# Linear attention inside a token-mixing tower: second batch normed and transposed ahead of the first chunks, and the two low-rank gate weights multiplied once on the chip

## The chip, the cores and the metric

One core of one Trainium2 chip runs the whole program. The metric is the device time of one execution in microseconds (us); before, the median of 3 runs is 814.39 us (812.89 to 815.2).

## What is computed

Token embeddings (4 sequences of 512 tokens, width 256) go through three blocks, each with a residual: a gated linear attention, a softmax attention, and a mixture of 8 experts. The change touches the first alone:

```python
q, k, v = x @ Wq, x @ Wk, x @ Wv          # x is the layernorm of h; 16 heads, 8 and 16 wide
gk = log_sigmoid(x @ Wgk1 @ Wgk2 + bgk2) / 16    # Wgk1 256x16, Wgk2 16x128
def step(h, inp):
    qt, kt, vt, gt = inp
    h = h * exp(gt)[..., None] + kt[..., None] * vt[..., None, :]
    return h, einsum('bhk,bhkv->bhv', qt * scale, h)
g = x @ Wg
o = o * rsqrt(mean(o * o) + 1e-5) * gnw * (g * sigmoid(g))
h = h + o.reshape(B, T, 256) @ Wo
```

## The kernel before, in words

Each stage is a block of per-engine programs written out by hand: an engine works through its own queue in order and waits on semaphores. A stage ends when all its engines are through. linear_attention (L156) is the first, and softmax attention, routing and experts follow. B = 4 batches (sequences), TT = 4 tiles or chunks of 128 tokens in each, KC = 2 halves of the width.

Per batch b the steps are: POOL adds the token bias to the gathered rows (add_bias, L237; batch 0's is on DVE); DVE takes mean and variance (moments, L648, bn_stats at L656); POOL makes 1/sigma with a power (deviations, L243, the power is L248); DVE norms into xn (layernorm, L667, work at L673); PE transposes xn (transposes, L425, L433), ScalarE copies it out of PSUM to xT (x_out, L293, L299). Then PE multiplies xT by the first gate weight (gate_low, L441, the matmul is L438 with 16 columns), ScalarE copies 16 rows out (low_rank, L301), PE multiplies by the second (gate_up, L446, L448), and DVE adds the bias (gate_bias, L676, L678). ScalarE makes the log-sigmoid (L305), DVE the sums of the decay (decay_sums, L680: L684, L685, L688), ScalarE the exponentials (L312), DVE scales queries and keys (queries_and_keys, L695, L701 to L716) and spreads them over heads (queries_by_head, L718, L721); POOL makes the carried queries (carried_queries, L250: L258 and L259). Values (L463), output gates (gates, L474, then tanh, L328, and gate, L728) and keys_up (L485, transposes of keys) stand beside these.

Per chunk t of a batch: PE makes the scores (L495, L506), DVE masks them (masked, L734, L740), PE weighs the values (weighted, L521, L534), and outer (L512, L519), own_state (L743) and carried (L539) bring the state along.

Each engine has a loop over passes p = 0 to 3: chunks of batch p, with the preparation of batch p + 1 and the closing of batch p - 1 between them, and at its end the norm and transposes of batch p + 2. In pass 0 the preparation of batch 1 starts from its moments; it is written out under `if not post` on each engine. xn, xT, mv, zb, e1, e_in are single buffers, and so are PSUM banks 6 and 7, used by transposes and most products.

Besides this, ScalarE (high_half, L339, two activations L344 and L348) and POOL (low_half, L231, L235) split the experts' raw weights into two float16 halves: low_half(n) waits for high_half(n), and the second activation of high_half(n) for low_half(n - 1). Four such pairs are done per pass. POOL's queue in pass p is add_bias(p+2), low_half(4p), low_half(4p+1), deviations(p+2), carried_queries(p+1), low_half(4p+2), low_half(4p+3).

SP fetches all weights ahead of the stage, in the first block (L2031 to L2045), and POOL issues the gathers of token rows: four tiles in the first block, twelve at the start of the stage (L263). Each engine but SP starts the stage with a wait for the constants.

## Time and profile before

| what | value |
|---|---|
| median of 3 runs | 814.39 us |
| profiled execution | 814.09 us |
| its span, first to last instruction | 812.3 us |
| mean granted TensorE clock | 0.912 |
| PE / DVE / ACT / POOL busy | 79% / 56% / 43% / 46% |
| linear attention | up to 204.7 us of the span |

PE is TensorE, DVE VectorE, ACT ScalarE, POOL GpSimd, SP SyncE. A line of the timeline has the start, the length, engine and line of the kernel, the operation with its output and input, the number of merged instructions, and in brackets how long the engine had been idle and who released it. PEclk is the granted clock, where 1.00 is 2.4 GHz and 0.50 is 1.2 GHz. In the first 34 us the profile has no record of the clock and prints 1.00; the length of the matmuls tells it there.

### The profile page before, as it was taken

What the parts mean: (1) busy time and instruction counts of PE and PEld (TensorE: products, weight loads), DVE (VectorE), ACT (ScalarE), POOL (GpSimd) and SP (SyncE); (2) the same over time, 40 slices, a digit from 0 to 9 for tenths busy, and PEclk for the clock granted to TensorE, in tenths of its full rate; (3) what the DMA queues carried; (4) which work ended last, traced back from release to release, by engine and by line L of the source; (5) the groups of instructions that cost most, each with busy time, mean ns of one, the idle gap of its engine ahead of it and who ended that gap; (6) DMA issues with size and microseconds to landing.
All of it is one profiled execution on the core that took longest, in us unless ns stands there. A gap on an engine that the chain in (4) does not pass through costs nothing. (4 is left out here: it accounts for less than half of the span.)

```text
span 812.3 us, 15852 instructions
## 1 busy us (share of the span) xinstructions
PE 639.3 (79%) x5567; PEld 417.5 (51%) x5568; DVE 458.7 (56%) x855; ACT 350.8 (43%) x652; POOL 376.0 (46%) x420
## 2 busy tenths in 40 slices
PE   0868999985657778878878776007999999999995
PEld 0333564654334444535545435004777777777774
DVE  2375796874585576487484422892444444444442
ACT  0424666454226646547565552552333333333331
POOL 2612421230580754836639200473555556555552
PEclk9996999997877998999998968557999999999999
DMA  7900000000210020021001112540222222222222
GB/s 197 352 1 1 1 2 1 2 1 1 71 44 29 2 73 1 2 85 47 2 23 58 27 52 91 95 139 27 40 39 48 42 39 39 41 49 39 39 39 27
DMA packets 32610, 38.81 MB, mean 48 GB/s; under 512 B 8256, under 2 KB 26448, under 8 KB 32560
## 3 DMA queue, kind: packets, MB, share of 16 engines
q1 hardware_dynamic: 23056, 25.78, 10.5%
q0 software_dynamic: 9504, 12.35, 8.8%
q8 instruction: 33, 0.54, 0.3%
q14 instruction: 17, 0.14, 0.1%
HBM read 28.59 MB, written 9.45 MB: 47 GB/s over the span
## 5 line engine op out<-in xcount | busy, mean ns | idle before, releaser
L1830 PE MATMUL psum<-w_gate_up,scratch 128*128 x936 | 147.7, 315 | 1.1 <-DVE scratch L1880 1.0
L1432 DVE TENSOR_REDUCE scratch<-psum 128x2 f16<-128x768 f32 (+3 forms) x88 | 93.8, 1125 | 42.7 <-PE psum L1183 42.5
L1830 PEld LDWEIGHTS psum<-w_gate_up,scratch 128*128 128x128 f16 x936 | 91.0, 98 | 48.8 <-issue 3.0
L1045 ACT ACTIVATE scratch<-psum 128x1024 f32<-128x1024 f32 (+1 forms) x96 | 85.1, 887 | 40.5 <-PE psum L1210 40.3
L1808 PE MATMUL psum<-scratch 128*128 x663 | 78.9, 273 | 2.2 <-DVE scratch L1908 2.2
L1761 POOL DMA_INDIRECT scratch<-weights,pick x39 | 37.0, 950 | 86.9 <-DVE scratch L1890 86.3
L1899 DVE SCALAR_TENSOR_TENSOR scratch<-psum,scratch 128x352 f32<-128x352 f32 x78 | 40.9, 524 | 64.2 <-ACT scratch L1863 64.2
L1863 ACT ACTIVATE scratch<-psum 128x352 f32<-128x352 f32 x78 | 36.1, 463 | 90.9 <-PE psum L1830 90.9
L1785 POOL DMA_INDIRECT out_y<-scratch,target x39 | 63.2, 1621 | 17.8 <-issue 11.3
L1808 PEld LDWEIGHTS psum<-scratch 128*128 128x128 f16 x663 | 64.8, 98 | 9.7 <-issue 2.5
L929 POOL TENSOR_TENSOR scratch<-scratch 128x256 f32<-128x256 f32 x32 | 23.2, 724 | 96.6 <-DVE scratch L1422 96.6
L1202 PE MATMUL psum<-scratch 64*128 64x512 f16 (+3 forms) x256 | 37.2, 332 | 31.1 <-ACT scratch L1045 28.0
L1871 ACT ACTIVATE scratch<-psum 128x640 f16<-128x640 f32 x39 | 27.4, 703 | 77.0 <-PE psum L1841 77.0
L235 POOL TENSOR_TENSOR w_gate_up<-w_gate_up 128x704 f16<-128x704 f32 x16 | 25.6, 1597 | 63.9 <-ACT w_gate_up L348 63.9
L1906 DVE TENSOR_TENSOR scratch<-psum,scratch 128x640 f16<-128x640 f32 x39 | 32.1, 824 | 38.5 <-ACT scratch L1872 38.5
L1224 PE MATMUL psum<-scratch 128*32 128x256 f32 (+3 forms) x512 | 49.9, 488 | 0.0
L1756 POOL DMA_INDIRECT scratch<-tokens,source x39 | 38.5, 988 | 18.9 <-issue 11.3
L1176 PE MATMUL psum<-scratch 64*128 64x128 f16 (+3 forms) x256 | 32.2, 309 | 15.1 <-DVE scratch L1432 15.1
L1145 PE MATMUL psum<-scratch 128*128 128x384 f16 x192 | 40.2, 355 | 4.4 <-DVE scratch L1407 2.9
L438 PE MATMUL psum<-scratch,n 128*128 128x512 f32 (+1 forms) x80 | 41.4, 660 | 2.5 <-ACT scratch L299 2.5
L740 DVE TENSOR_TENSOR scratch<-psum,const 128x512 f32<-128x512 f32 x64 | 39.6, 681 | 5.6 <-PE psum L506 5.4
L1029 ACT ACTIVATE scratch<-psum 128x512 f16<-128x512 f16 x64 | 34.9, 603 | 16.5 <-PE psum L1158 16.1
(222 smaller groups left out, 1232.0 us busy)
## 6 DMA issues: line engine op xcount, KB each, us to landing
w_gate_up<-in_wg SPq DMA_DIRECT2D x16, 352.0 KB, 9.9
w_gate_up<-in_wu SPq DMA_DIRECT2D x16, 352.0 KB, 4.1
n<-in_wd SPq DMA_DIRECT2D x40, 128.0 KB, 2.3
tokens<-n SPq DMA_DIRECT2D x4, 512.0 KB, 3.8
out_y<-h SPq DMA_DIRECT2D x4, 512.0 KB, 4.7
n<-in_wd SPq DMA_DIRECT2D x16, 64.0 KB, 2.4
scratch<-tokens,source POOLq DMA_INDIRECT x39, 2.8
scratch<-weights,pick POOLq DMA_INDIRECT x39, 2.3
```

Of the source, the lines that this page charges most:

```text
L438: m = eng.matmul(ps[0:n, bank(at, b), :], w[:, k, :], xT[:, k, :], start=k == 0, stop=k == KC - 1)
L740: eng.tensor_tensor(att[:, g, :, :], ps[:, g, :].rearrange("p (j n) -> p j n", j=HPG), spread(c("upto"), 1, HPG), ALU.mult).then_inc(sem[" ...
L1045: eng.activation(pT[:, g // 2 % 2, 2 * i:2 * i + 2, 0:w], ps[:, slot:slot + 2, 0:w], ACT.Exp)\
L1145: m = eng.matmul(ps[:, project_bank(v, t), 0:3 * UH * HD], n1T[:, k, i, t * P:(t + 1) * P], w[:, k, j, :, v % 2, :], start=k == 0 and i == ...
L1202: eng.matmul(ps[:, bank + r, at:at + T - kt * P], kT[half_rows(r), u % 2, a, kt * P:(kt + 1) * P], qT[half_rows(r), u % 2, a, kt * P:T], s ...
L1224: m = eng.matmul(ps[32 * j:32 * j + 32, OUT, kt * P:T], va[:, u % 3, kt, h * (HD + 1):h * (HD + 1) + 32], pT[:, level % 2, j, at:at + T - ...
L1432: eng.tensor_reduce(mxn[:, :, a0:a0 + n, t], of_heads, AX.X, ALU.max, negate=True).then_inc(sem["mx"], 1)
L1756: eng.indirect_dma_start(out=xin[:, j % 2, :], out_offset=None, in_=s.tokens, in_offset=bass.IndirectOffsetOnAxis(ap=s.source[:, j:j + 1], ...
L1785: eng.indirect_dma_start(out=s.out, out_offset=bass.IndirectOffsetOnAxis(ap=s.target[:, j:j + 1], axis=0), in_=y[:, j % 2, :], in_offset=N ...
L1808: m = eng.matmul(ps[:, 7, 0:D], hT[:, a, q, :], s.wd[:, bass.ds(e * len(HC) + q, 1), b, :].rearrange("p a n -> p (a n)"), start=q == 0 and ...
L1830: m = eng.matmul(ps[:, 2 * u + which, 0:HH], xT[:, r, a, k, :], w[:, bass.ds(e * KC + k, 1), b, u * HH:(u + 1) * HH] .rearrange("p a n -> ...
L1899: eng.scalar_tensor_tensor(half, ps[:, 2 * u + 1, 0:HH], 1 / W_SCALE, half, ALU.mult, ALU.mult)\
```

## The change

The two gate weights are transposed and multiplied on the chip once, ahead of everything else of the stage, into wgk (256 x 128, held as two 128 x 128 tiles). PE uses banks 0 and 1 for it, ScalarE copies twice (gate_weights on both engines). gate_low, low_rank and gate_up are replaced by one decay_gate per batch, a product of xT with wgk. The two weights are fetched earlier and have their own semaphore.

The moments, norm and transposes of batch 1 leave pass 0: DVE has moments(1) behind decay_sums(0) and layernorm(1) behind gate(0, 1); PE has transposes(1) ahead of scores(0, 0), with keys_up(0) behind; ScalarE has x_out(1) ahead of keys_out(0); POOL has deviations(1) ahead of carried_queries(0). All passes have the same order now. On DVE gate_bias stands right behind masked(p, 0). On ScalarE high_half(4p) stands behind log_squares and high_half(4p+1) behind values_out.

```diff
--- before.py
+++ after.py
@@ -162,7 +162,8 @@
     ar, more = Arena(s.scratch, s.scratch_words), Arena(s.late_slots, X * KC * HID)
     xn = ar.take(TT, D)
     xT = ar.take(KC, T)
-    z1T = ar.take(T)
+    low = ar.take(KC * P)
+    wgk = ar.take(KC, P)
     zb = ar.take(T)
     e1 = ar.take(T)
     ls = ar.take(T)
@@ -196,10 +197,10 @@
 
 
     bank = lambda name, b: (BANKS_0 if b == 0 else BANKS)[name]
-    BANKS = dict(T0=6, T1=7, z1=7, gk=7, q=7, k=6, v01=7, v23=6, g0=7, g1=6, ksT=6)
-    BANKS_0 = dict(T0=6, T1=7, z1=7, gk=7, q=2, k=3, v01=0, v23=1, g0=4, g1=5, ksT=6)
+    BANKS = dict(T0=6, T1=7, gk=7, q=7, k=6, v01=7, v23=6, g0=7, g1=6, ksT=6)
+    BANKS_0 = dict(T0=6, T1=7, gk=7, q=2, k=3, v01=0, v23=1, g0=4, g1=5, ksT=6)
     SP, MSQ, Y, Y_LAST = 6, (7, 6), (7, 6), (4, 5)
@@ -262,8 +263,8 @@
         deviations(0)
         s.gather_tokens(eng, range(TT, NT))
         add_bias(1)
+        deviations(1)
         carried_queries(0)
-        deviations(1)
         for p in range(B):
             if p + 2 < B:
                 add_bias(p + 2)
@@ -298,9 +299,11 @@
                     eng.wait_ge(sem["gp"], b * KC)
                 eng.activation(xT[:, k, :], ps[:, bank(f"T{k}", b), :], ACT.Copy).then_inc(sem["xT"], 1)
 
-        def low_rank(b):
-            eng.wait_ge(sem["z1p"], b + 1)
-            eng.activation(z1T[0:LOW, :], ps[0:LOW, bank("z1", b), :], ACT.Copy).then_inc(sem["z1"], 1)
+        def gate_weights():
+            eng.wait_ge(sem["lowp"], 1)
+            eng.activation(low[0:LOW, :], ps[0:LOW, 0, 0:KC * P], ACT.Copy).then_inc(sem["low"], 1)
+            eng.wait_ge(sem["wgkp"], 1)
+            eng.activation(wgk, ps[:, 1, 0:KC * P].rearrange("p (k n) -> p k n", k=KC), ACT.Copy).then_inc(sem["wgk"], 1)
 
         def log_sigmoid(b):
 
@@ -373,30 +376,23 @@
                 eng.wait_ge(sem["ln"], b * KC + k + 1)
                 eng.activation(ogT[:, k, :], ogT[:, k, :], ACT.Exp, scale=-0.5).then_inc(sem["rinv"], 1)
 
+        gate_weights()
         x_out(0)
-        low_rank(0)
         log_sigmoid(0)
         values_out(0, 0)
         exponentials(0)
         values_out(0, 1)
         tanh(0, 0)
         tanh(0, 1)
+        x_out(1)
         keys_out(0)
         for p in range(B):
             pre, post, two = p + 1 < B, p > 0, p + 2 < B
-            if not post:
-                high_half(0)
-                high_half(1)
-                x_out(1)
-            if pre:
-                low_rank(p + 1)
-            if post:
-                high_half(4 * p)
             if pre:
                 log_sigmoid(p + 1)
             if post:
                 log_squares(p - 1)
-                high_half(4 * p + 1)
+            high_half(4 * p)
             if pre:
                 exponentials(p + 1)
             if post:
@@ -404,6 +400,7 @@
             if pre:
                 values_out(p + 1, 0)
                 values_out(p + 1, 1)
+            high_half(4 * p + 1)
             high_half(4 * p + 2)
             results_out(p)
             high_half(4 * p + 3)
@@ -423,8 +420,8 @@
         eng.wait_ge(s.const_in, 32)
 
         def transposes(b, k):
-            if b == 1 and k == 0:
-                eng.wait_ge(sem["st"], TT - 1)
+            if b == 1 and k == 1:
+                eng.wait_ge(sem["zb"], 1)
             if b >= 2:
                 eng.wait_ge(sem["sg"], (b - 1) * KC + 2 - k)
             for t in range(TT):
@@ -438,15 +435,24 @@
                 m = eng.matmul(ps[0:n, bank(at, b), :], w[:, k, :], xT[:, k, :], start=k == 0, stop=k == KC - 1)
             m.then_inc(sem[name], 1)
 
-        def gate_low(b):
-            eng.wait_ge(s.gla_w_in, s.gla_w_n)
+        def gate_weights():
+
+            eng.wait_ge(s.low_in, 32)
+            for k in range(KC):
+                m = eng.transpose(ps[0:LOW, 0, k * P:(k + 1) * P], s.wgk1[:, k, :], c("ident"))
+            m.then_inc(sem["lowp"], 1)
+            eng.wait_ge(sem["low"], 1)
+            for k in range(KC):
+                m = eng.matmul(ps[:, 1, k * P:(k + 1) * P], low[0:LOW, k * P:(k + 1) * P], s.wgk2[0:LOW, :],
+                               start=True, stop=True)
+            m.then_inc(sem["wgkp"], 1)
+
+        def decay_gate(b):
+            if b == 0:
+                eng.wait_ge(s.gla_w_in, s.gla_w_n)
+                eng.wait_ge(sem["wgk"], 1)
             eng.wait_ge(sem["xT"], (b + 1) * KC)
-            project(b, "z1", s.wgk1, LOW, "z1p")
-
-        def gate_up(b):
-            eng.wait_ge(sem["z1"], b + 1)
-            eng.matmul(ps[:, bank("gk", b), :], s.wgk2[0:LOW, :], z1T[0:LOW, :], start=True, stop=True)\
-               .then_inc(sem["gkp"], 1)
+            project(b, "gk", wgk, P, "gkp")
 
         def queries(b):
             if b == 1:
@@ -456,6 +462,8 @@
             project(b, "q", s.gwq, P, "qp")
 
         def keys(b):
+            if b == 1:
+                eng.wait_ge(sem["st"], TT - 1)
             if b >= 2:
                 eng.wait_ge(sem["ln"], (b - 1) * KC)
             project(b, "k", s.gwk, P, "kp")
@@ -484,7 +492,7 @@
 
         def keys_up(b):
             eng.wait_ge(sem["kst"], b + 1)
-            if b and b + 1 < B:
+            if b + 1 < B:
                 eng.wait_ge(sem["xT"], (b + 2) * KC)
             if b + 1 == B:
                 eng.wait_ge(sem["sg"], B * KC)
@@ -571,26 +579,26 @@
                                    s.gwo[:, k, :], start=k == 0, stop=k == KC - 1)
             m.then_inc(sem["yp"], 1)
 
+        gate_weights()
         transposes(0, 1)
         transposes(0, 0)
-        gate_low(0)
-        gate_up(0)
+        decay_gate(0)
         queries(0)
         keys(0)
         values(0, 0)
         values(0, 1)
         gates(0, 0)
         gates(0, 1)
+        transposes(1, 1)
+        transposes(1, 0)
+        scores(0, 0)
         keys_up(0)
-        scores(0, 0)
         for p in range(B):
             pre, post, two = p + 1 < B, p > 0, p + 2 < B
-            if pre and post:
-                gate_low(p + 1)
+            if pre:
+                decay_gate(p + 1)
             outer(p, 0)
             weighted(p, 0)
-            if pre and post:
-                gate_up(p + 1)
             outer(p, 1)
             scores(p, 1)
             outer(p, 2)
@@ -600,20 +608,12 @@
             weighted(p, 1)
             scores(p, 2)
             carried(p, 1)
-            if not post:
-                transposes(1, 1)
-                transposes(1, 0)
-                gate_low(1)
-                gate_up(1)
-            elif pre:
+            if pre:
                 queries(p + 1)
                 keys(p + 1)
             weighted(p, 2)
             scores(p, 3)
             carried(p, 2)
-            if not post:
-                queries(1)
-                keys(1)
             if pre:
                 values(p + 1, 0)
                 values(p + 1, 1)
@@ -790,32 +790,26 @@
         layernorm(0)
         gate_bias(0)
         decay_sums(0)
+        moments(1)
         queries_and_keys(0)
         queries_by_head(0)
         gate(0, 0)
         gate(0, 1)
+        layernorm(1)
         for p in range(B):
             pre, post, two = p + 1 < B, p > 0, p + 2 < B
             masked(p, 0)
+            if pre:
+                gate_bias(p + 1)
             own_state(p, 0)
-            if pre and post:
-                gate_bias(p + 1)
             own_state(p, 1)
             own_state(p, 2)
             masked(p, 1)
-            if not post:
-                moments(1)
-                layernorm(1)
-                masked(0, 2)
-                gate_bias(1)
-            if two and not post:
-                moments(2)
             if pre:
                 decay_sums(p + 1)
-            if two and post:
+            if two:
                 moments(p + 2)
-            if post:
-                masked(p, 2)
+            masked(p, 2)
             if pre:
                 queries_and_keys(p + 1)
             else:
@@ -1983,7 +1977,8 @@
         s.gnw_t = sb("gnw", [P, 1]); s.gnw_half = s.gnw_t[:, :]
         s.ids_in, s.const_in, s.gla_w_in, s.vec_in = sem("ids_in"), sem("const_in"), sem("gla_w_in"), sem("vec_in")
         s.rows_in = [sem(f"rows_in{b}") for b in range(B)]
-        s.gla_w_n, s.vec_n = 16 * 7, 16 * 3 + 1
+        s.gla_w_n, s.vec_n = 16 * 5, 16 * 3 + 1
+        s.low_in = sem("low_in")
         s.quad = sb("quad", [P, T])
         table_views(s.quad, CONST_LATE)
         s.late_in, s.const_late = sem("late_in"), a["const_late"]
@@ -2032,12 +2027,12 @@
             def _(eng):
                 eng.dma_start(s.ids[:, :], a["ids"]).then_inc(s.ids_in, 16)
                 eng.dma_start(const[:, :], a["const"]).then_inc(s.const_in, 16)
+                eng.dma_start(s.wgk1[:, :, :], kc("Wgk1")).then_inc(s.low_in, 16)
+                eng.dma_start(s.wgk2[0:LOW, :], a["Wgk2"]).then_inc(s.low_in, 16)
                 eng.dma_start(s.gnw_half, a["gnw"]).then_inc(s.vec_in, 16)
                 eng.dma_start(s.tok_bias, a["tok_bias"].partition_broadcast(P)).then_inc(s.vec_in, 16)
                 eng.dma_start(s.bgk2, a["bgk2"]).then_inc(s.vec_in, 16)
                 eng.dma_start(const_first, a["const_first"]).then_inc(s.const_in, 16)
-                eng.dma_start(s.wgk1[:, :, :], kc("Wgk1")).then_inc(s.gla_w_in, 16)
-                eng.dma_start(s.wgk2[0:LOW, :], a["Wgk2"]).then_inc(s.gla_w_in, 16)
                 eng.dma_start(s.gwq[:, :, :], kc("Wq")).then_inc(s.gla_w_in, 16)
                 eng.dma_start(s.gwk[:, :, :], kc("Wk")).then_inc(s.gla_w_in, 16)
                 eng.dma_start(s.wvg[:, :, 0:D], kc("Wv")).then_inc(s.gla_w_in, 16)
```

## Rows read from the trace of the kernel before

**Rows 1.** Page, part 4: the chain that ended last, by engine.
```profile
PE 30%; DMA 1%; issue 0%; POOL 0%; DVE 0%; ACT 0%; POOLq 0%; SPq 0%
```

**Rows 2.** Busy time by stretch: us, busy us (count) by engine, PEclk, DMA, GB/s.
```profile
92.90:130.00 37.10, 35.01 (x284) 20.86 (x281) 30.18 (x57) 21.15 (x34) 11.99 (x10) 1.00 0.01 1
```

**Rows 3.** Timeline, opening: start us, us, engine, line, tiles, count, [idle before, releaser].
```profile
20.29 1.56 DVE L673 TENSOR_SCALAR scratch<-h,scratch 128x256 f32<-128x256 f32 x4 [1.70 <-POOL scratch L248]
...
22.47 1.28 ACT L299 ACT_TABLE_LOAD   x1 [22.47 <-PE psum L433]
...
24.99 3.57 PE L438 MATMUL psum<-scratch,n 128*16 128x512 f32 x4 [1.76 <-ACT scratch L299]
...
29.24 2.07 PE L448 MATMUL psum<-scratch,n 16*128 16x512 f32 x2 [0.68 <-ACT scratch L303]
...
31.35 0.75 DVE L678 TENSOR_SCALAR scratch<-psum,bgk 128x512 f32<-128x512 f32 x1 [9.50 <-PE psum L448]
```

**Rows 4.** Timeline, opening, up to the first chunk of batch 0.
```profile
35.24 2.36 POOL L241 TENSOR_TENSOR h<-h,n 128x1024 f32<-128x1024 f32 x1
...
35.48 2.68 DVE L684 SCALAR_TENSOR_TENSOR scratch<-scratch 128x512 f32<-128x512 f32 x1 [3.38 <-ACT scratch L310]
...
41.40 0.69 DVE L701 SCALAR_TENSOR_TENSOR scratch<-psum,scratch 128x512 f32<-128x512 f32 x1 [1.26 <-ACT scratch L317]
...
44.24 1.67 DVE L721 TENSOR_SCALAR w_gate_up<-scratch,n 128x512 f32<-128x512 f32 x4
...
45.97 1.15 PE L506 MATMUL psum<-w_gate_up 32*128 32x256 f32 x16 [1.23 <-DVE w_gate_up L721]
...
47.13 2.48 DVE L740 TENSOR_TENSOR scratch<-psum,const 128x512 f32<-128x512 f32 x4
```

**Rows 5.** Timeline, pass 0: second batch normed, transposed, projected.
```profile
55.96 1.39 DVE L656 BATCH_NORM_STATS2 scratch<-h 128x6 f32<-128x256 f32 x4
...
59.44 4.44 DVE L673 TENSOR_SCALAR scratch<-h,scratch 128x256 f32<-128x256 f32 x4 [1.67 <-POOL scratch L248]
...
66.04 3.57 PE L438 MATMUL psum<-scratch,n 128*16 128x512 f32 x4 [0.78 <-ACT scratch L299]
...
72.40 0.75 DVE L678 TENSOR_SCALAR scratch<-psum,bgk 128x512 f32<-128x512 f32 x1 [6.13 <-PE psum L448]
```

**Rows 6.** Busy time by stretch, around two stops of PE.
```profile
58.40:61.70 3.30, 0.04 (x1) 0.00 (x0) 2.26 (x2) 0.00 (x0) 3.30 (x3) 1.00 0.00 0
61.70:75.30 13.60, 11.03 (x58) 4.84 (x62) 7.01 (x17) 4.64 (x7) 3.16 (x4) 0.50 0.01 1
...
181.40:184.50 3.10, 0.70 (x6) 0.51 (x4) 3.03 (x4) 0.00 (x0) 0.68 (x1) 1.00 0.00 0
184.50:187.90 3.40, 3.10 (x7) 2.52 (x8) 0.24 (x1) 2.55 (x4) 0.41 (x1) 0.51 0.00 0
```

**Rows 7.** Timeline, pass 1, from its first chunk to the decay sums.
```profile
92.96 2.48 DVE L740 TENSOR_TENSOR scratch<-psum,const 128x512 f32<-128x512 f32 x4 [1.80 <-PE psum L506]
...
96.83 1.12 PE L448 MATMUL psum<-scratch,n 16*128 16x512 f32 x2
...
103.65 0.68 DVE L684 SCALAR_TENSOR_TENSOR scratch<-scratch 128x512 f32<-128x512 f32 x1
```

**Rows 8.** Timeline, what ACT and POOL have queued between the values and tanh.
```profile
42.64 0.62 POOL L259 TENSOR_TENSOR scratch<-scratch 128x256 f32<-128x256 f32 x1
...
58.18 1.05 POOL L248 TENSOR_TENSOR scratch<-scratch,const 128x4 f32<-128x4 f32 x1
...
86.78 1.55 POOL L235 TENSOR_TENSOR w_gate_up<-w_gate_up 128x704 f16<-128x704 f32 x1 [5.20 <-ACT w_gate_up L348]
...
88.42 0.79 ACT L348 ACTIVATE w_gate_up<-w_gate_up 128x704 f16<-128x704 f32 x1
...
117.52 0.66 ACT L325 ACTIVATE w_gate_up<-psum 128x256 f32<-128x256 f32 x2 [1.07 <-PE psum L470]
...
125.16 0.60 ACT L332 ACTIVATE scratch<-psum 128x512 f32<-128x512 f32 x1 [2.85 <-PE psum L438]
```

More of the change, by code:

```diff
@@ L198, in linear_attention @@
     bank = lambda name, b: (BANKS_0 if b == 0 else BANKS)[name]
-    BANKS = dict(T0=6, T1=7, z1=7, gk=7, q=7, k=6, v01=7, v23=6, g0=7, g1=6, ksT=6)
-    BANKS_0 = dict(T0=6, T1=7, z1=7, gk=7, q=2, k=3, v01=0, v23=1, g0=4, g1=5, ksT=6)
+    BANKS = dict(T0=6, T1=7, gk=7, q=7, k=6, v01=7, v23=6, g0=7, g1=6, ksT=6)
+    BANKS_0 = dict(T0=6, T1=7, gk=7, q=2, k=3, v01=0, v23=1, g0=4, g1=5, ksT=6)
     SP, MSQ, Y, Y_LAST = 6, (7, 6), (7, 6), (4, 5)
-    names = ["h", "mv", "rstd", "xn", "xTp", "xT", "z1p", "z1", "gkp", "qp", "kp", "vp", "v", "gp", "th", "sg",
+    names = ["h", "mv", "rstd", "xn", "xTp", "xT", "lowp", "low", "wgkp", "wgk", "gkp", "qp", "kp", "vp", "v", "gp", "th", "sg",
              "zb", "lsig", "ls", "dout", "exps", "qd", "kst", "qx", "qi", "ksTp", "ksT", "ap", "att", "used", "sp", "st",
```

## The prediction, made before the changed kernel was run

> **What bounds the kernel now.** I read the chain that ended last first [rows 1]. It runs back through TensorE for 30% of the span and stays within the experts at the end, so it says nothing of linear attention, which ends at 204.7 us. The diff touches this stage only, and the stages are divided by barriers, so I forecast the end of the stage and carry every later microsecond over unchanged. The second view is the busy time by stretch. Pass 1 of the stage is dense: PE is busy for 35.0 of 37.1 us and DVE for 30.2 [rows 2]. Two other stretches aren't. In the opening everything waits in one chain: norm, transposes, low-rank gate, its copy, second gate matmul, bias, log-sigmoid [rows 3, 4]. In pass 0 the second batch goes through the same chain in the middle of the chunks: moments at 55.96, norm at 59.44, low-rank matmul at 66.04, bias only at 72.40 [rows 5]. There PE stops after 58.4, and the granted clock is 0.50, the 1.2 GHz level, from 61.7 to 75.3 [rows 6]. That stretch is the prize. I mark passes by the start of masked(p, 0) on DVE: 47.13 for pass 0 and 92.96 for pass 1 [rows 4, 7], so pass 0 takes 45.8 us.
>
> **The gate weights.** Ahead of the first transposes PE gets two transposes and two small products, and ScalarE two copies. PE has nothing before 20.3 and ScalarE nothing before 22.47 [rows 3], and the two weights are fetched first, so I price this at nothing; the cover is the wait for the gathered rows, and without it it would be about 3 us, an estimate from a table load and two short copies. It also draws the 1.28 us table load out from between the transposes and their copies [rows 3]. The transposes themselves end a little later than the load starts, so I take 0.9 of it: the first product starts at 24.1. The four low-rank matmul instructions (3.57 us) become four that are as long with 128 columns of weights. The copy and the second product (up to 31.31) go, so that the gate bias starts at 27.7, not 31.35: 3.7 us earlier [rows 3].
>
> **The opening.** This gain is mostly eaten. DVE does the decay sums by 34.5 (they start 4.1 us after the bias [rows 3, 4], and POOL isn't in their way now), and then comes moments(1). It waits for add_bias(1) on POOL, which is queued behind twelve gathers and ends at 37.60 [rows 4], whatever the gate does. Queued behind that wait on DVE are queries_and_keys(0) and all else. From the start of moments to the start of POOL's power is 2.2 us, of which 0.3 is a POOL instruction [rows 5, 8]. So queries_and_keys(0) starts at 39.5, not 41.40, and its 2.84 us [rows 4] bring it to 42.3. On POOL deviations(1) takes until 40.9 (2.2 and 1.05), carried_queries(0) about 1.1, the second half of it 0.62 [rows 8]. Then add_bias(2), before held back to 59.2, runs at once, at 42.1 to 44.5. It meets queries_by_head(0), 42.3 to 44.0 if alone.
>
> What such a meeting costs is in the rows: L684 beside POOL's L241 took 2.68 and ended 0.56 after it, where alone it takes 0.68 [rows 4, 7]; the four L673 took 4.44 beside POOL, 1.56 alone [rows 3, 5]. So the later starts are held to POOL's end: queries_by_head(0) ends at 46.2 (bounds: 44.0 if they pass each other, 46.7). I take 46.2, as both rows show a full block.
>
> On this the Trainium skill (SBUF — State Buffer, "SBUF: two separate sides") says that VectorE in a two-port mode, or with two SBUF inputs, and GpSimd take their shared ports as an exclusive lock for a whole instruction. The trace agrees, with the 2.68 us above. If they shared bandwidth instead, the meeting would cost some 1 us less in the sum.
>
> Then the two gates (1.2 us, from 45.91 to 47.13 [rows 4]) and the moved layernorm(1), 47.4 to 48.9, beside nothing on POOL. PE's transposes(1) and only then scores(0, 0) are queued: **the first chunk waits for the second batch now.** From the start of layernorm to the end of transposes I take 3.1 us: before the first copy of transposed data could begin 2.2 us after the norm's start [rows 3], and four more transposes follow. So scores(0, 0) starts at 50.5 instead of 45.97. PE has had no work from about 39, when the gates' products end, to 48. The two stops of rows 6 (0.04 of 3.3 us busy, and 0.70 of 3.1) were both followed by a clock of 0.50, so I count the scores at 1.2 GHz: about 2.2 instead of 1.15 us, and masked(0, 0) starts at 52.5. **Opening: 5.4 us lost** (bounds: 2 and 7).
>
> **Pass 0.** After the stop that ended at 184.5 PE was back at full clock after 3.4 us of 3.1 busy [rows 6]; I take 3.1 us of dense work, that is up to 53.6, then full clock. Scores to 52.7, the three transposes of keys_up at half clock to 53.7, the gate product of batch 1 (half of 3.57) and its sums ready at 55.6. From there I use pass 1 as it is. There outer(1, 0) starts at 95.2 and masked(1, 1) ends at 103.65; gate_up sits in between on the path with 1.05 us (1.12 busy [rows 7]), as DVE's bias and own_state(1, 1) wait for it. So 8.5 less 1.05: masked(0, 1) ends at 63.1. From 103.65 to the end of values_out(2) at 118.2 [rows 7, 8] it is 14.5 us. Of these 1.1 is one more meeting with POOL at L688, which falls away, as low_half(0) comes earlier: 76.5. The norm and the transposes, the whole chain of rows 5, aren't in it any more.
>
> **The end of a pass gets a new queue.** On ScalarE high_half(4p+1) now stands behind values_out, so ahead of tanh there are three halves instead of two. And POOL has deviations(p+2) and carried_queries(p+1) behind low_half(4p+1), so the layernorm of the batch after next, and low_half(4p+2), wait for it, and high_half(4p+3) for that, and tanh for that. Priced by rows 8: high_half(1) 1.6 (two of 0.79), low_half(1) 1.6, deviations(2) 1.4, carried_queries(1) 1.15, low_half(2) 1.6, the last copy of high_half(3) 0.8, sum 8.2: tanh(1, 0) at 84.8. In pass 1 of the kernel before the same distance, 118.2 to 125.16, is 7.0, and ScalarE stood idle for 2.85 of it, waiting for PE [rows 8]. In pass 0 PE is done with the gates' products at 81.5, so this queue, not PE, is last. Two tanh and a gate bring 86.8. PE has stopped from 81.5 to 86, so by rows 6 the clock is low again: transposes 1.1, scores 2.0, and masked(1, 0) starts at 89.9. It was 92.96: **opening and pass 0 together gain 3.1 us.** The layernorm of batch 2 is under this queue and costs nothing by itself; without that cover it would be its 1.4 us.
>
> **Passes 1 to 3.** Pass 1 loses gate_up from PE and DVE's waits: 1.05. Its start at 1.2 GHz makes the gate product late for DVE by 0.8, and the new queue, 8.2 against 7.0, with 1.3 us taken up because tanh(2, 0) and tanh(2, 1) were 1.7 us apart and may close up to 0.6, costs 0.3. Net 0. Pass 2 loses 1.05 and has no deviations in its queue: gain 1.05 (bounds 0 and 1.5). The copies of the low-rank result (0.6 us of ScalarE each) were beside other work: nothing. Pass 3 has only halves in another order: 0, at most 0.6 lost where POOL meets normalise(2).
>
> **Sum**: 5.4 lost in the opening, 8.5 gained in pass 0 (45.8 to 37.4), 0 in pass 1, 1.05 gained in pass 2. That is 4.1 us off the profiled execution's 814.09 (a span of 812.3 and 1.8 around it), which is 0.3 below the median of 814.39: **810.0 us**.
>
> **The rivals.**
> 1. The clock doesn't sink at the end of pass 0. For it: other short stops in pass 1 left it at 1.00 [rows 2]. Against: this stop is over 4 us. Transposes and scores 1.3 shorter, and 0.8 in pass 1: 807.9. Chance 0.12.
> 2. add_bias(2) doesn't meet queries_by_head(0), 2.2 us less in the opening: 807.8. Chance 0.12; it hangs on POOL's timing within 0.3 us.
> 3. The new queue isn't last at the end of pass 0 (the change does just what it means to do). Then PE's end at 81.5 leads by one tanh, gate, transposes and scores at full clock to 84.4, 5.5 less, and 0.8 in pass 1: 803.7. Chance 0.06.
> 4. The new queue is longer: each of layernorm's four steps stands between POOL's instructions, in passes 0 and 1. About 1.2 each: 812.4. Chance 0.15.
> 5. Slower: the clock stays low. After the stop at 58.4 it stayed at 0.50 for 13.6 us [rows 6]. If it does so after both new stops, that is 10.5 us more at half clock in each of passes 0 and 1, half of it on the path: 10.4 more, 820.4. Against it: PE's work was thin in that stretch and is dense here. It decides from 8 us of added low clock in all. Chance 0.08.
>
> **How the numbers follow.** My forecast has 0.47, with 808 to 812 as its own range. The range takes in rivals 1, 2 and 4 and the bound of a longer opening: 805.5 to 814.5, and leaves out rivals 3 and 5. A measurement of this kernel can tell about 0.3%, 2.4 us, from no change: faster is below 812.0. Rivals 1 to 3 and most of the forecast lie there (0.68); same gets the rest of it and rival 4 (0.24), slower rival 5 (0.08).
>
> **What would show it.** The start of masked(0, 0) near 52.5 and of masked(1, 0) near 90; an L721 step of queries_by_head(0) beside L241; the granted clock near 45 to 53 and 84 to 91; tanh(1, 0) released by a copy of high_half(3), not by PE; between masked(1, 0) and masked(2, 0) about 37 us, and the pass after it 1 us shorter than its 33.3. Wrong it would be if PE's work in pass 0 isn't paced like that of pass 1, or if the opening's POOL queue is shorter.

## The result, and the profile after

The changed kernel takes 805.83 us (median of 4, 805.48 to 806.05) against 814.8: a ratio of 0.9881, 95% interval 0.9833 to 0.9928. Run again it gave 0.9888 (0.9858 to 0.9918). The gain is 9.0 us, 1.2% of the whole; the forecast was 4.1 us (810.0), with 805.5 at the lower end of its range.

The profiled execution took 805.98 us with a span of 804.2. From its timeline, the opening, that is what stands in the place of [rows 3, 4]. The numbers of the lines are those of the changed kernel: L435 is the product of a batch with a weight, L430 the transposes, L514 the scores, L678 the gate bias, L684 the decay sums, L673 the norm, L731 the gate and L740 the mask on DVE, L242 the addition of the token bias on POOL.

```profile
13.79 1.28 ACT L304 ACT_TABLE_LOAD   x1 [13.79 <-PE psum L442]
...
16.76 0.38 ACT L306 ACTIVATE scratch<-psum 128x256 f32<-128x256 f32 x1 [1.31 <-PE psum L446]
...
24.51 3.75 PE L435 MATMUL psum<-scratch 128*128 128x512 f32 x4 [0.78 <-ACT scratch L300]
...
28.30 0.75 DVE L678 TENSOR_SCALAR scratch<-psum,bgk 128x512 f32<-128x512 f32 x1 [5.95 <-PE psum L435]
...
32.43 0.69 DVE L684 SCALAR_TENSOR_TENSOR scratch<-scratch 128x512 f32<-128x512 f32 x1 [3.38 <-ACT scratch L313]
...
36.40 2.38 POOL L242 TENSOR_TENSOR h<-h,n 128x1024 f32<-128x1024 f32 x1
...
38.81 1.41 DVE L656 BATCH_NORM_STATS2 scratch<-h 128x6 f32<-128x256 f32 x4 [3.70 <-POOL h L242]
...
43.13 2.52 POOL L242 TENSOR_TENSOR h<-h,n 128x1024 f32<-128x1024 f32 x1
...
43.37 2.30 DVE L716 TENSOR_TENSOR scratch<-scratch 128x4 f32<-128x4 f32 x1
...
49.05 2.21 PE L430 MATMUL psum<-const,scratch 128*128 128x128 f32 x8 [9.62 <-DVE scratch L673]
...
51.18 2.09 PE L514 MATMUL psum<-w_gate_up 32*128 32x256 f32 x16
...
53.29 1.89 DVE L740 TENSOR_TENSOR scratch<-psum,const 128x512 f32<-128x512 f32 x3 [3.42 <-PE psum L514]
```

The last copy of the gate weights (L306) ends at 17.1, ahead of the first norm at 20.8, so their product costs nothing. The bias comes 3.05 us earlier than in [rows 3], and the decay sums (L684) don't meet POOL's addition. Then moments(1) waits 3.70 us for POOL, an instruction that is four elements wide (L716, 0.16 us elsewhere in this trace) takes 2.30 us beside the second addition, and the first chunk starts at 53.3, not at 47.1. PE stood idle for 9.62 us. The end of pass 0 in the same view:

```profile
75.57 0.66 ACT L328 ACTIVATE w_gate_up<-psum 128x256 f32<-128x256 f32 x2 [1.07 <-PE psum L478]
...
79.61 1.04 POOL L249 TENSOR_TENSOR scratch<-scratch,const 128x4 f32<-128x4 f32 x1
...
80.85 2.88 DVE L673 TENSOR_SCALAR scratch<-h,scratch 128x256 f32<-128x256 f32 x4 [4.36 <-POOL scratch L249]
...
83.35 0.79 ACT L351 ACTIVATE w_gate_up<-w_gate_up 128x704 f16<-128x704 f32 x1 [1.49 <-POOL w_gate_up L236]
84.05 1.06 ACT L335 ACTIVATE scratch<-psum 128x512 f32<-128x512 f32 x2
...
85.40 1.97 PE L430 MATMUL psum<-const,scratch 128*128 128x128 f32 x8 [4.76 <-DVE scratch L731]
...
89.41 2.48 DVE L740 TENSOR_TENSOR scratch<-psum,const 128x512 f32<-128x512 f32 x4 [3.46 <-PE psum L514]
```

From the values (L328) on, this is the new queue: tanh (L335) stands behind the last copy of high_half(3) (L351), and that behind POOL's low_half (L236); PE stops for 4.76 us. The busy time by stretch, as in [rows 2, 6] (the engines in the order PE, weight loads of PE, DVE, ACT, POOL), shows both stops and the clock behind them:

```profile
39.50:48.90 9.40, 0.00 (x0) 0.00 (x0) 9.23 (x22) 0.56 (x1) 4.76 (x5) 0.71 0.01 5
43.50:53.70 10.20, 4.66 (x27) 3.20 (x28) 6.74 (x12) 1.20 (x2) 2.15 (x1) 0.50 0.00 1
80.70:85.40 4.70, 0.00 (x0) 0.00 (x0) 3.63 (x6) 3.21 (x6) 3.66 (x4) 0.90 0.01 2
84.40:91.30 6.90, 5.90 (x29) 4.17 (x30) 3.18 (x6) 3.44 (x7) 6.03 (x6) 0.51 0.00 1
```

Put side by side by the start of masked(p, 0), the start of softmax attention and that of routing (three profiles of each kernel):

| kernel | p=0 | p=1 | p=2 | p=3 | softmax starts | softmax takes | median |
|---|---|---|---|---|---|---|---|
| before | 47.13 | 92.96 | 129.99 | 163.34 | 204.96 | 303.3 | 814.8 |
| before, 2nd and 3rd | 46.78, 45.99 | 92.86, 92.83 | 129.91, 129.88 | 163.29, 163.25 | 205.53, 205.62 | 303.3, 303.3 | |
| changed | 53.29 | 89.41 | 126.02 | 158.51 | 200.32 | 300.2 | 805.8 |
| changed, 2nd and 3rd | 53.29, 53.24 | 90.01, 89.74 | 125.67, 126.56 | 158.17, 159.04 | 198.47, 200.95 | 300.3, 300.2 | |

By the means of three profiles the span is 9.2 us shorter: 5.5 in linear attention (205.4 less 199.9), 3.1 in softmax attention, whose code nobody touched, 0.4 in routing (43.3 less 42.9 us from its start to the experts' first matmul) and 0.3 in the experts. The last two are no steady gain: one profile of before had 42.9 us in routing as well.

### The profile page after: what moved, and what is told of

It is laid out like the page before. It is cut to its first block and busy times, and to the rows that moved or that the text cites. A ratio compares the mean times of both kernels' runs of the same rounds, so it can differ in the third digit from the quotient of the medians.

```text
span 804.2 us, 15844 instructions
## 1 busy us (share of the span) xinstructions
PE 629.3 (78%) x5565; PEld 419.1 (52%) x5566; DVE 457.0 (57%) x855; ACT 349.5 (43%) x650; POOL 376.7 (47%) x420
## 5 line engine op out<-in xcount | busy, mean ns | idle before, releaser
L1039 ACT ACTIVATE scratch<-psum 128x1024 f32<-128x1024 f32 (+1 forms) x96 | 85.1, 886 | 37.4 <-PE psum L1204 36.6
L1857 ACT ACTIVATE scratch<-psum 128x352 f32<-128x352 f32 x78 | 36.1, 463 | 91.1 <-PE psum L1824 91.1
L236 POOL TENSOR_TENSOR w_gate_up<-w_gate_up 128x704 f16<-128x704 f32 x16 | 26.0, 1623 | 99.0 <-ACT w_gate_up L351 99.0
L1218 PE MATMUL psum<-scratch 128*32 128x256 f32 (+3 forms) x512 | 48.0, 471 | 0.0
L740 DVE TENSOR_TENSOR scratch<-psum,const 128x512 f32<-128x512 f32 x64 | 39.7, 682 | 10.6 <-PE psum L514 10.5
L1139 PE MATMUL psum<-scratch 128*128 128x384 f16 x192 | 40.3, 356 | 4.4 <-DVE scratch L1401 2.9
L1884 DVE TENSOR_SCALAR scratch<-psum,scratch 128x256 f32<-128x256 f32 x39 | 18.9, 484 | 33.2 <-PE psum L1802 33.2
```

Of the source, the lines that this page charges most:

```text
L740: eng.tensor_tensor(att[:, g, :, :], ps[:, g, :].rearrange("p (j n) -> p j n", j=HPG), spread(c("upto"), 1, HPG), ALU.mult).then_inc(sem[" ...
L1039: eng.activation(pT[:, g // 2 % 2, 2 * i:2 * i + 2, 0:w], ps[:, slot:slot + 2, 0:w], ACT.Exp)\
L1139: m = eng.matmul(ps[:, project_bank(v, t), 0:3 * UH * HD], n1T[:, k, i, t * P:(t + 1) * P], w[:, k, j, :, v % 2, :], start=k == 0 and i == ...
L1218: m = eng.matmul(ps[32 * j:32 * j + 32, OUT, kt * P:T], va[:, u % 3, kt, h * (HD + 1):h * (HD + 1) + 32], pT[:, level % 2, j, at:at + T - ...
```

## The experiments

**One part at a time.** weights_only has the new functions in the order of before:

```diff
 # PE, pass 0, in the place of before
                 transposes(1, 1)
                 transposes(1, 0)
-                gate_low(1)
-                gate_up(1)
+                decay_gate(1)
```

> Only the product of the two gate weights, on the order of the kernel before. Theory (each queue in order, priced by rows): the first gate bias 3 us earlier and L684 no longer beside POOL's L241, so masked(0, 0) near 43.3, not 47.13; in pass 0 norm to bias 2.8 us shorter; 1 us less in each of passes 1 and 2. The stage ends 8 to 9 us earlier than in the kernel before, that is earlier than with the whole change (200.3): near 196.5. Rival (the move is where the gain comes from): the stage ends only 2 to 3 us earlier than before, near 202.

move_only keeps low rank and takes the new order:

```diff
+        transposes(1, 1)
+        transposes(1, 0)
         scores(0, 0)
         keys_up(0)
 ...
-            if pre and post:
+            if pre:
                 gate_low(p + 1)
```

> Only the move of batch 1's norm and transposes with the new order of the halves, low-rank product kept. Theory: moments(1) still waits for add_bias(1), L684 meets L241 again, masked(0, 0) near 55, and 1 to 2 us more than with the whole change in each of passes 0 to 2: the stage ends within 2 us of the kernel before's 204.7. Rival (the move is the gain): the stage ends near 202 or earlier.

halves_early is the changed kernel with two halves back in place:

```diff
+            high_half(4 * p)
             if pre:
                 log_sigmoid(p + 1)
             if post:
                 log_squares(p - 1)
-            high_half(4 * p)
+            high_half(4 * p + 1)
 ...
-            high_half(4 * p + 1)
```

> The changed kernel with high_half(4p) and high_half(4p+1) back ahead of log_sigmoid and exponentials. Theory (at the end of pass 0 the queue of ScalarE and POOL is last, with 4 us over PE): tanh(1, 0) is released by PE, masked(1, 0) starts 4.5 to 5.5 us earlier than 89.41, the granted clock stays at 1.00 there, and the stage ends 5 to 6.5 us earlier, near 194.5. Rival (PE's products of gates are last anyway): masked(1, 0) moves by under 1 us.

| kernel | p=0 | p=1 | softmax starts | softmax takes | median | ratio |
|---|---|---|---|---|---|---|
| weights_only | 43.39 | 86.66 | 196.13 | 302.9 | 805.65 | 0.991 (0.9877 to 0.9944) |
| move_only | 54.00 | 92.59 | 206.58 | 300.5 | 813.03 | 0.9991 (0.9969 to 1.0012) |
| halves_early | 53.36 | 83.80 | 193.34 | 300.2 | 799.08 | 0.9839 (0.9793 to 0.9885) |

In the stage, the weights alone gain 9.2 us on the mean of before and the move alone loses 1.2; the whole gains 5.5, less than the weights. The median of weights_only, 8.7 us under that of the kernel before in the same round (814.36), agrees with a gain in the stage alone. In the time of the whole program the weights alone are level with the whole change (805.65 against 805.83 and 805.43 us), as softmax attention keeps its longer time there. Both rivals that put the gain into the move fall. The opening of weights_only is the chain without its meeting (L691 are the decay sums there, L747 the mask):

```profile
32.48 0.69 DVE L691 SCALAR_TENSOR_TENSOR scratch<-scratch 128x512 f32<-128x512 f32 x1 [3.38 <-ACT scratch L313]
...
37.10 0.69 DVE L708 SCALAR_TENSOR_TENSOR scratch<-psum,scratch 128x512 f32<-128x512 f32 x1 [1.95 <-ACT scratch L320]
...
43.39 2.48 DVE L747 TENSOR_TENSOR scratch<-psum,const 128x512 f32<-128x512 f32 x4 [0.27 <-PE psum L516]
```

The decay sums take 0.69 us where [rows 4] has 2.68, as they start ahead of the addition at 36.4. And halves_early shows what the queue at the end of a pass costs. Its timeline and busy time there (L351 is again the last copy of high_half(3)):

```profile
79.41 0.79 ACT L351 ACTIVATE w_gate_up<-w_gate_up 128x704 f16<-128x704 f32 x1
80.10 1.17 ACT L335 ACTIVATE scratch<-psum 128x512 f32<-128x512 f32 x2
...
81.46 1.25 PE L430 MATMUL psum<-const,scratch 128*128 128x128 f32 x8 [0.82 <-DVE scratch L731]
...
80.70:85.40 4.70, 3.94 (x31) 2.53 (x32) 2.88 (x5) 3.74 (x7) 4.23 (x6) 1.00 0.01 2
```

PE stops 0.82 us instead of 4.76, the clock stays at 1.00, masked(1, 0) comes 5.6 us earlier, and the stage ends 7.0 earlier (6.6 by the mean of three). So the new place of the halves costs more than the move gains: with the halves ahead again the move is worth 2.8 us over weights_only (193.3 to 196.1). Each of the two is one profile, and the stage's end repeats only within 2.5 us; but the same 2.9 us stand at the start of each of passes 1 to 3, and the medians lie 6.6 us apart, of which softmax attention accounts for 2.7.

**The opening.** In halves_bias POOL's second addition waits:

```diff
+            if p + 2 < B and p:
+                add_bias(p + 2)
             low_half(4 * p)
+            if not p:
+                add_bias(2)
```

> As halves_early, and add_bias(2) on POOL behind low_half(0), so that it doesn't meet queries_by_head(0). Theory (a full block of DVE by POOL's 2.5 us addition): L716 takes 0.15, not 2.30 us, masked(0, 0) starts at 51.1, not 53.3, and the stage ends 2 us earlier than with halves_early, near 191.3, if nothing else meets the addition. Rival (the opening is held by the moments and the transposes, not by this meeting): masked(0, 0) moves by under 0.5 us.

On DVE in the opening:

```profile
43.33 0.15 DVE L718 TENSOR_TENSOR scratch<-scratch 128x4 f32<-128x4 f32 x1
43.52 1.67 DVE L723 TENSOR_SCALAR w_gate_up<-scratch,n 128x512 f32<-128x512 f32 x4
...
51.10 1.29 DVE L742 TENSOR_TENSOR scratch<-psum,const 128x512 f32<-128x512 f32 x2 [3.42 <-PE psum L516]
```

0.15 us instead of 2.30, and the chunk 2.26 us earlier than in halves_early: the block is shown, by its whole price. But only 0.65 us of it reach the stage's end (192.69), and masked(1, 0) is 0.6 earlier. Its median of 801.02 (ratio 0.9841, 0.9803 to 0.9879) isn't below that of halves_early, so my 2 us for the stage was wrong. The other 1.6 us are lost by 59 us, in two places. The clock is at 0.50 until 52.9, so the gate product of batch 1, which now starts at 51.71, takes 2.50 us (1.88 in halves_early, behind the end of the low clock), and the bias is only 1.5 us ahead. Then the moved addition meets another DVE instruction with two inputs in SBUF, L752, which takes 1.34 us (0.49 in halves_early):

```profile
51.71 2.50 PE L437 MATMUL psum<-scratch 128*128 128x512 f32 x4
...
55.51 2.35 POOL L242 TENSOR_TENSOR h<-h,n 128x1024 f32<-128x1024 f32 x1
...
56.80 1.34 DVE L752 SCALAR_TENSOR_TENSOR scratch<-scratch 128x256 f32<-128x256 f32 x1
```

best1 adds a new order in the opening:

```diff
-        moments(1)
         queries_and_keys(0)
+        moments(1)
 ...
-        deviations(1)
         carried_queries(0)
+        deviations(1)
 ...
+        scores(0, 0)
         transposes(1, 1)
         transposes(1, 0)
-        scores(0, 0)
```

> halves_bias, and in the opening queries_and_keys(0) ahead of moments(1) on DVE, carried_queries(0) ahead of deviations(1) on POOL, scores(0, 0) ahead of batch 1's transposes on PE. Theory (the first chunk waits for add_bias(1) and for the second batch, and needs neither): masked(0, 0) starts at 47, 6 us earlier than 53.3, the first bias of pass 0 (L678) 3 to 4 us earlier, and the stage ends near 189. Rival (the second batch's chain is on the path of pass 0 anyway, so that it is only put off): masked(0, 0) near 47, but the stage ends within 1 us of halves_bias.

masked(0, 0) started at 45.86, masked(1, 0) at 80.57, and the stage ended at 188.46: 4.2 us ahead of halves_bias. The rival (only put off) falls, if by less in the profiles that follow, where the same order ended the stage at 190.84 and 190.93. Its median was 798.95, ratio 0.9801 (0.9761 to 0.984), and softmax took 303.4.

> best1 unchanged, with more rounds. Theory: its stage ended at 188.5, 12 us before that of the changed kernel, but softmax attention had the longer 303.4 us in that profile, so its median of 799 is a high draw: 796 to 799 with more executions, and under 0.982 of the kernel before. Rival: it is no faster than halves_early's 799.1.

Again 800.02 (0.9834, 0.9792 to 0.9877), stage end 190.84, softmax 303.3. That is no better than halves_early, though its stage ends 2.5 to 5 us earlier. The softmax stage takes 3 us of it back, in both profiles.

**Behind the stage.** A fill of 128x1024 at the end of the stage (0.91 us in the trace, 1.1 with the gap before it) shifts all that follows:

```diff
         add_outputs(B - 1, 1)
+        for _ in range(1):
+            o.after(eng.memset(xn, 0.0))
```

> The changed kernel with one fill of 128x1024 at the end of the stage (about 1.2 us), so that all later stages start 1.2 us later. Two theories on the 3.6 us that the changed kernel gains behind the stage, where the kernel before had one more stretch of granted clock 0.50 (464.5 to 474.7): it hangs on where the later work falls on the clock's own steps, then the sum may move by anything from 1.2 to 4.8 us, and the stretches of 0.50 behind 430 us sit elsewhere; or it is fixed by the order of the work, then all of the later stages move by 1.2 us alone and the stretches with them.

> The kernel before with one fill of 1.2 us at the stage's end. Theory A (the stretches of 0.50 behind the stage are drawn in each execution): executions spread over 811 to 817 as those of the kernel before do, median 1.2 us higher. Theory B (they hang on when the stage ends): a shift of the whole by something other than 1.2 us, 2 us less or more.

after_pad1 took 809.02, 3.2 us more than the changed kernel and not 1.2: softmax began at 202.20 and took 301.6. before_pad1 took 815.87, 1.1 us more than before, and softmax 302.7. The kernels themselves again:

> The changed kernel once more, unchanged, with more rounds. Behind the stage its first profile had no stretch of 0.50 near 460 to 470, and 605.7 us lay between the stage's end and the whole time, where the kernel before and the one with the weights alone had 609. Theory A (drawn anew in each execution): some of the new executions lie 3 us higher, 808.5 to 809.5, and the mean gain over the kernel before comes down to 5 to 7 us. Theory B (fixed by the order of the work): all executions lie at 805.5 to 806.5.

> The kernel before, unchanged, profiled a second time. The measured gain is 9 us, of which the first pair of profiles puts 4.6 in the stage and 3.5 behind it. Theory A (the stretches of 0.50 fall anew in each execution, in the stage and behind it, and the first profile of before was one with an early end of the stage): the stage ends between 205 and 208, and softmax attention takes 300.3 or 303 us, either. Theory B (behind the stage the order of the work fixes it): 303 us in each profile of this kernel.

> As before_again, a third draw: theory A, the stage's end and the length of softmax attention differ from the first two; theory B, 303 us again.

> The changed kernel a third time. Theory A: the stage ends between 198 and 201, and softmax attention takes 300.3 or 303 us, either. Theory B: 300.3 us again.

Their profiles are in the first table. after_again gave a median of 805.43 us (804.06 to 807.88) and before_again 814.86 (811.98 to 816.8). So the stage's end is drawn anew, over 2.5 us in the changed kernel, but softmax attention isn't: 303.3 in three profiles of three before, 300.2 or 300.3 in three of three after. I had put "drawn in each execution" as theory A; it holds for linear attention, and theory B for what follows, as far as profiled executions tell.

Lined up by the start of softmax attention, instruction by instruction, the two kernels run alike (within 0.1 us) for 241 us. Then one instruction comes late. DVE in the kernel before, in the changed kernel, and in after_tiny1 (below):

```profile
446.21 0.26 DVE L1438 RECIPROCAL scratch<-psum 128x16 f32<-128x16 f32 x1 [0.44 <-PE psum L1234]
446.50 0.42 DVE L1443 TENSOR_TENSOR wqkv<-psum,scratch 128x256 f32<-128x256 f32 x1
```

```profile
441.62 0.26 DVE L1432 RECIPROCAL scratch<-psum 128x16 f32<-128x16 f32 x1 [0.44 <-PE psum L1228]
442.06 0.42 DVE L1437 TENSOR_TENSOR wqkv<-psum,scratch 128x256 f32<-128x256 f32 x1 [0.17 <-DVE scratch L1432]
```

```profile
442.20 0.26 DVE L1434 RECIPROCAL scratch<-psum 128x16 f32<-128x16 f32 x1 [0.44 <-PE psum L1230]
442.50 0.42 DVE L1439 TENSOR_TENSOR wqkv<-psum,scratch 128x256 f32<-128x256 f32 x1
```

The changed kernel has 0.44 us between the two starts, the others 0.29 and 0.30. From there on all of PE's work stands 0.14 us later in relation to the others (against after_tiny1, 0.04 us early turns into 0.10 late) until the clocks part. Some 15 us later PE's work is thin in both, and this is what the clock does, in the busy time by stretch of before and then of the changed kernel:

```profile
461.30:464.50 3.20, 1.53 (x23) 0.60 (x23) 0.69 (x1) 2.12 (x3) 0.00 (x0) 0.99 0.00 0
464.50:474.70 10.20, 8.06 (x63) 3.23 (x64) 0.87 (x3) 4.87 (x10) 0.00 (x0) 0.50 0.01 2
```

```profile
456.70:459.90 3.20, 1.67 (x22) 0.58 (x20) 0.69 (x1) 1.96 (x3) 0.00 (x0) 1.00 0.00 0
459.90:470.10 10.20, 6.25 (x80) 2.95 (x80) 1.91 (x3) 8.03 (x17) 1.17 (x2) 1.00 0.01 2
```

In before, where PE had been busy for 1.53 us just ahead of it, the clock went to 0.50 for 10.2 us; in the changed kernel, with 1.67 us in the same code, it stayed at 1.00. In that time 63 matmul instructions were done against 80: the 3 us. Of the 14 profiles taken up to here the pause of 0.14 us was in each of the six in which softmax took 300.2 to 300.5 and in none of the eight with 301.6 to 303.4. Counted in the trace, DVE has 357 instructions (waits with a record of their own among them) ahead of the softmax stage in the six, and 358 to 360 in the eight. Between before and the changed kernel it is one such wait of layernorm (for the semaphore rstd) that is gone; the working instructions are 241 in both. Three kernels change this number and leave the order of the work alone:

```diff
 # after_tiny1, in idle time of DVE
         decay_sums(0)
+        for _ in range(1):
+            o.after(eng.memset(stats[:, 0, 0:1], 0.0))
         moments(1)
 # before_merge and best1_merge
-        for b in range(2):
-            o.after(eng.memset(vz[:, b, :, :, 1:3, :], 0.0))
+        o.after(eng.memset(vz.rearrange("p b t j a d -> p (b t j) a d")[:, :, 1:3, :], 0.0))
```

> The changed kernel with one fill of a single column on DVE, in its idle time ahead of moments(1); everything of the stage stays in place. In the profiles so far the softmax stage takes 300.2 to 300.5 us where DVE's queue has 357 recorded instructions ahead of it (the changed kernel three times, move_only, halves_early, halves_bias), and 301.6 to 303.4 where it has 358 to 360. Theory B1 (the count of DVE's queue places a 0.14 us pause ahead of the scaling of the last heads, and that decides on one stretch of 0.50): the stage ends near 199 to 201 as before, the pause goes, softmax attention takes about 303 us, and the median rises by 2 to 3 us to 808. Rival: chance; 300.3 us again, median 805.6.

> The kernel before with the two fills of vz made one, so one or two instructions fewer on DVE, in its idle time. Theory B1: if the count ahead of the softmax stage is 357, softmax attention takes 300.3 us, not 303.3, and the median falls by 2 to 3 us, to 812, with nothing of linear attention changed. With another count the theory only says that the pause and the 3 us go together. Rival: no change, 814.5.

> best1 with the same merged fill. Theory B1: with 357 instructions softmax attention takes 300.3 us instead of 303.4, and the median falls from 799.5 to 796.5. Rival: no change.

| kernel | DVE instructions | pause | softmax starts | softmax takes | median | ratio |
|---|---|---|---|---|---|---|
| after_tiny1 | 359 | no | 200.86 | 303.0 | 808.75 | 0.9926 (0.9903 to 0.9949) |
| before_merge | 357 | yes | 205.63 | 303.9 | 813.58 | 0.9976 (0.9953 to 0.9999) |
| best1_merge | 357 | yes | 190.93 | 300.3 | 796.61 | 0.9788 (0.9751 to 0.9825) |

One fill of a single column (0.06 us, at 35.17) where DVE was idle costs the changed kernel 3 us, in a stretch that comes 425 us later, with the stage's end where it was:

```profile
460.50:470.70 10.20, 8.06 (x63) 3.23 (x64) 0.88 (x3) 4.87 (x10) 0.00 (x0) 0.50 0.01 2
```

One instruction fewer gives best1 the 3 us, and makes it the fastest kernel here. before_merge is the exception: the pause came, and with it the 0.14 us by which PE's work moved back against before_again, but the stretch of 0.50 came too (behind 1.53 us of PE work, as in before), and its executions lie between 807.6 and 817.9:

```profile
462.60:465.80 3.20, 1.53 (x23) 0.60 (x24) 0.69 (x1) 2.12 (x3) 0.00 (x0) 0.99 0.00 0
465.80:476.00 10.20, 8.07 (x63) 3.24 (x64) 0.88 (x3) 4.88 (x10) 0.00 (x0) 0.50 0.01 2
```

241 us into the stage its profile was already 0.48 us behind the first profile of before, as far as the second and third of before were (0.42 and 0.49); move_only, 0.37 behind, had the pause and was spared the stretch. So the pause isn't the only thing that sets where the work falls when the clock goes down, and it alone is not enough to save the stretch. That the count decides whether the pause stands at this place is shown by 17 profiles of 17, three of them of kernels that change little else. Why it does, no run here shows.

## Why the prediction was right or wrong

- **Gate weights at nothing, bias 3.7 us earlier**: the cover was there, and the size came out smaller. 3.05 in the first pair of profiles, of which 0.5 is lost because the stage began later (SP's first load of it at 12.92, not 12.43). That isn't the change's doing: in the second profile of before it is at 13.09. There and in the third the second gate product took 1.12 us, not 2.07, so by the means of three the bias is 2.7 us earlier (31.0 to 28.3).
- **moments(1) waits for POOL, the second addition blocks DVE by 2.2 us**: right, with 2.15 on L716, one instruction ahead of the one I named; halves_bias takes it away.
- **Opening 5.4 lost**: 6.2 in the first pair, 6.6 by the means. The scores at half clock took 2.09 us for 2.2. (The forecast's own terms give 52.7 for the first chunk, 50.5 and 2.2, not 52.5.)
- **Clock at 0.50, near 45 to 53 and 84 to 91**: 43.5 to 53.7 and 84.4 to 91.3. Rival 1 falls.
- **Queue at the end of pass 0 is last, 8.2 us, masked(1, 0) at 89.9**: 7.8 us and 89.41. That the start of pass 1 fits so well is in part luck: the opening lost 0.8 us more than forecast and pass 0 gained 1.2 more (36.1 us, not 37.4). The clock came back at 53.7, where the forecast had 53.6, so that a chunk that starts later has less of its work at 1.2 GHz, which accounts for some of it. Rival 4, a queue of 1.2 us more, falls. Rival 3, the change as it is meant, falls, and halves_early is that rival made real: I had 5.5 us for it, it showed 5.6.
- **Passes 1 and 2, net 0 and 1.05 gained**: 0.4 and 0.9 in the first pair of profiles, 0.7 and 0.9 by the means.
- **The stage, 4.1 gained**: 4.6 in that pair, 5.5 in the means. Two terms that stood at 0 are mis-sized there, each by 0.7 us in the means: pass 1, and pass 3 with the end of the stage, which took 40.3 to 41.9 us in the three profiles of the changed kernel and 41.6 to 42.4 in those of before.
- **"Carry every later microsecond over unchanged"**: this step failed; it put what the change does behind the stage at nothing, with no reason but the barriers between the stages. Softmax attention took 3.1 us less, routing 0.4 and the experts 0.3, with not one instruction of theirs changed. The change leaves DVE's queue one recorded wait shorter ahead of that stage, a pause of 0.14 us appears in it, and one stretch of half clock doesn't come. In after_tiny1, with the number raised again, the pause is gone, the stretch is back and the 3 us are lost. 4.1 was forecast; by the means of the profiles 5.5 came in the stage and 3.7 behind it.
- **Rival 2, no meeting in the opening**: falls, by the 2.30 us of L716. **Rival 5, slower by clocks that stay low**, falls too: the stops did bring low clocks, of 10.2 and 6.9 us, but the first ended 0.4 us after the first chunk began and the second 4.0 us after the scores did.
- **The lock on shared ports** (Trainium skill, SBUF — State Buffer, "SBUF: two separate sides"): halves_bias agrees, 2.30 us to 0.15 for an instruction that meets the addition or doesn't. The other reading, shared bandwidth, had some 1 us less for this meeting.

What the forecast could have told, and didn't, is what each part of the change is worth by itself: its sum over the stage hid 9.2 us from the weights and 3.8 lost by the rest.

## What to carry to other kernels

When a batch's preparation is pulled ahead, write down for each queue what now stands behind it: here the first chunk, and at the end of the pass the tanh behind POOL's share of unrelated weight halves, which cost 6.6 us of the gain. Run each part of a change alone: in its own stage one half of this one was worth more than the whole, and in the whole program as much. And a difference that shows up in code nobody touched is to be lined up instruction by instruction before it is put down to the change; the fastest version here (best1_merge, 796.61 us, 0.9788 of the kernel before) owes some 3 us of its time to two fills made one in idle time, and in before_merge the same edit brought no such gain.

## What the runs showed of the hardware that I had not expected

- A pause of 0.14 us between two DVE instructions that is there with 357 recorded instructions of DVE ahead of the stage and not with 358 to 360, in 17 of 17 profiles.
- A shift of 0.14 us in PE's work, in the same code, stands between 10.2 us at 1.2 GHz and none, and 3 us of the whole (changed kernel against after_tiny1, best1_merge against best1); in before_merge the same shift changed nothing.
- Softmax attention, 300 us long, repeats within 0.2 us from profile to profile of one kernel, while the 200 us of linear attention ahead of it spread over 2.5 us in the changed kernel and 0.7 in the kernel before.
